# Second block of a two-layer graph attention kernel: where weight pieces are split, the first head's rows, and the last head's first chunk

## What was changed

In the second block (a) ScalarE splits an elu's two weight pieces behind that elu and no longer ahead of it, and the pieces of every third chunk are split at step 5 of the next weight pass; (b) the rows of the first head (scores and maxima) are spread to all partitions by small matmuls and evacuated from PSUM, where a store and a broadcast load did it, and the features of the first two heads are spread over the first weight pass; (c) the last head's first chunk is multiplied tile by tile together with its z pass, and the elu of the third head's last chunk stands inside that weight pass, in another buffer; (d) the last layer's first load of h1 is issued ahead of its late weights. In the first block the seventh head's output stays in SBUF, and in both last layers the high halves of the first weight tile are multiplied ahead of its low half.

```diff
-        h_out = {HA - 1: h_last[0], HA + KB - 2: h_last[1], HA + KB - 1: h_last[0]}
+        h_out = {HA - 2: hl_out[:, :, :], HA - 1: h_last[0], HA + KB - 2: h_last[1], HA + KB - 1: h_last[0]}
...
+        BESIDE_W = 5
+        ELU_W = HA + KB - CC - 1
+        BESIDE_FIRST = [range(5 + t, 6 + t) for t in range(7)] + [range(12, 18), range(18, 20)]
+
+        def late_of(n):
+
+            return LATE_AT[n - HA] if (n - HA) % CC != CC - 2 else range(0)
...
-            def load_h1t(slots, scratch, nk, total, d0):
+            def load_first(slots, scratch, nk, total):
 
                 h1_in_dram(pool, total)
                 pool.dma_start(slots[0][:, 0:nk], scratch[0, :, 0:nk]).then_inc(h1t_in[0], 16)
+
+            def load_rest(slots, scratch, nk, total, d0):
+
                 pool.wait_ge(ul_done, total)
...
-            load_h1t(h1t_a, h1s_0, HA - 1, HA, D1)
+            load_first(h1t_a, h1s_0, HA - 2, HA)
+            load_rest(h1t_a, h1s_0, HA - 2, HA, D1)
...
+            pool.wait_ge(ul_done, ELU_W + 1)
             arows(2, arow, as2_1.rearrange("h c -> (h c)"), ad2_1.rearrange("h c -> (h c)"), (lin_done, D2 + HB * T))
             for i in range(2):
                 pool.wait_ge(late_stored[i], 16 * KB)
+            pool.wait_ge(lo_done, T * HL[G2])
             for k, n, view in w2b_early:
                 pool.dma_start(view, w2b_s[:, k:k + n]).then_inc(w2b_in[0], 16)
+            load_first(h1t_b, h1s_1, KB - 2, HA + KB)
             for k, n, view, tiles in W2B_LATE:
                 pool.wait_ge(a_used, T * HA + (T - 1) * HL[G2 - 1] + tiles)
                 pool.dma_start(view, w2b_s[:, k:k + n]).then_inc(w2b_in[1], 16)
-            load_h1t(h1t_b, h1s_1, KB - 2, HA + KB, D3)
+            load_rest(h1t_b, h1s_1, KB - 2, HA + KB, D3)
...
             store_rows(G1, 2, 1)
-            load_as(G1)
             late_io(LATE[0])
             late_io(LATE[1])
-            row_of_m(G1, lambda: store_rows(G1 + 2, 2, 2))
+            store_rows(G1 + 2, 2, 2)
...
+                        pe.wait_ge(hi_done, q0 + 1)
+                        for d in range(4):
+                            tile(0, d, out_of(g, d), True, False, ((0, 0), (0, 1)))
                     pe.wait_ge(lo_done, q0 + t + 1)
                     for d in range(4):
-                        last = tile(t, d, out_of(g, d), t == 0, t == T - 1)
+                        if t == 0:
+                            tile(0, d, out_of(g, d), False, False, ((1, 0),))
+                            continue
+                        last = tile(t, d, out_of(g, d), False, t == T - 1)
                         if t == T - 1:
                             last.then_inc(o_done, 1)
                 for d in range(4, T):
...
                     turn_scores(G1, 2, 2)
+                    spread_row(al_src[0:P, G1, :], (3, 4, 5), PIECES)
                 if t >= 2:
                     pe.wait_ge(al1_used, T + t - 1)
                 pair_scores(1, t, PS[0:P, t % 2, 0:4])
+                if t == 4:
+                    pe.wait_ge(alt_used, 2)
+                    pe.wait_ge(al1_used, T + 5)
+                    pe.wait_ge(m_done, G1 + 1)
+                    pe.wait_ge(spread_used, spreads(G1, 3))
+                    spread_row(pcol[0:P, 0, :], (3, 4, 5), PIECES)
+                    spread_row(pcol[0:P, 1, :], (0, 1, 2), PIECES)
+                    pe.wait_ge(spread_used_v, spreads(G1, 6) // 2)
             head_features(1, 0)
             pe.wait_ge(al1_used, 2 * T)
-            pe.wait_ge(alt_used, 2)
             turn_scores(G1 + 2, 2, 2)
-            turn_m(G1, 3)
-            for t in range(1, T + 5):
+            for t in range(1, T + 2):
                 if t < T:
                     head_features(1, t)
-                if t >= 5:
-                    if t == 5:
+                if t >= 2:
+                    if t == 2:
                         pe.wait_ge(alt_used, 3)
-                        pe.wait_ge(mt_used, rows(G1))
-                    chunk(0, -1, t - 5)
-                    chunk(0, 0, t - 5)
+                        pe.wait_ge(spread_used, spreads(G1, 6))
+                    chunk(0, -1, t - 2)
+                    chunk(0, 0, t - 2)
             for k in range(HB):
-                for c1 in range(0 if k else 1, CC):
+                joint = k in (0, HB - 1)
+                for c1 in range(1 if joint else 0, CC):
                     for t in range(T):
-                        if (c1 == 0 and t == 7) if k else (c1 == 1 and t == 2):
+                        if (c1 == 1 and t == 2) if joint else (c1 == 0 and t == 7):
                             turn_z(HA + k, 0)
-                        if c1 == 1 and (1 <= t < 4 if k else 5 <= t < 8):
-                            spread_z(HA + k, t - (1 if k else 5))
+                        if c1 == 1 and (5 <= t < 8 if joint else 1 <= t < 4):
+                            spread_z(HA + k, t - (5 if joint else 1))
                         if c1 == 1 and t == (6 if k else 9) and k + 1 < HB:
                             turn_m(G1 + k + 1)
                         chunk(k, c1, t)
...
                             head_features(k + 2, t)
                         if t >= 1:
                             chunk(k + 1, -1, t - 1)
+                            if k + 2 == HB:
+                                chunk(k + 1, 0, t - 1)
             second_layer(G2, 2, D3, 128, KB, h1t_b, w2b)
 
         def a_free(eng, g, t):
...
+        def elu_in(n, at):
+
+            return (wf[:, 0:N], wf[:, N:2 * N]) if n == ELU_W else (ring[:, at, :], ring[:, at + 1, :])
+
         def out_free(eng, n):
...
+
+                k, t = i // T, i % T
+                head_high(k, t)
+                if i == 0:
                     scores_out(2, 1, 2)
-                scores_in(1, t, PS[0:P, t % 2, 0:4])
-                if t in (3, 7):
-                    split_jobs(LATE[t // 4])
-            head_high(1, 0)
-            scores_out(2, 2, 2)
-            m_out(G1, 3)
-            weights_of(G1, lambda t: head_high(1, t + 1) if t + 1 < T else None)
+                    row_out_of(G1, 0, as_b, PIECES, (3, 4, 5))
+                if k == 0:
+                    scores_in(1, t, PS[0:P, t % 2, 0:4])
+                if i == T:
+                    scores_out(2, 2, 2)
+                if i in (3, 7):
+                    split_jobs(LATE[i // 4])
+
+            for i in range(5):
+                first_features(i)
+            row_out_of(G1, 3, p_b[:, 0, :], PIECES, (3, 4, 5))
+
+            def beside_first(t):
+                for i in BESIDE_FIRST[t] if t < len(BESIDE_FIRST) else ():
+                    first_features(i)
+
+            weights_of(G1, beside_first)
 
...
-                split_jobs(LATE_AT[n - HA])
                 elu_exp(n, 128, n, 0)
                 elu_high(n, 128, 0)
+                split_jobs(late_of(n))
                 act.wait_ge(ul_done, n + 1)
 
             for k in range(HB):
                 n = HA + k * CC
-                if k >= 1:
+                if k >= 1 and n - 1 != ELU_W:
                     elu(n - 1)
                 act.wait_ge(z_done, k + 1)
                 sums_out(slice(0, 1), 3 * (5 * k % 2))
                 z_out(HA + k, 128, range(3))
                 elu(n)
-                if k + 1 < HB:
+                if 1 <= k + 1 < HB:
                     m_out(G1 + k + 1)
                 for c in range(1, CC - 1):
                     elu(n + c)
+
+                def beside(t):
+                    if t >= LAG and k + 2 < HB:
+                        head_high(k + 2, t - LAG)
+                    if t == BESIDE_W:
+                        split_jobs(LATE_AT[k * CC + CC - 2])
+                    if k + 2 == HB and t == 5:
+                        elu_exp(ELU_W, 128, ELU_W, 0)
+                    if k + 2 == HB and t == 7:
+                        elu_high(ELU_W, 128, 0)
+                        split_jobs(late_of(ELU_W))
+
                 if k + 1 < HB:
-                    weights_of(G1 + k + 1, lambda t: head_high(k + 2, t - LAG) if t >= LAG and k + 2 < HB else None)
+                    weights_of(G1 + k + 1, beside)
             elu(HA + KB - 1)
             second_layer(G2, 2 + HB, D3)
...
-                    dve.wait_ge(asb_in, 16 * rows(g))
+                    if g == G1:
+                        dve.wait_ge(spread_used, spreads(g, 3))
+                    else:
+                        dve.wait_ge(asb_in, 16 * rows(g))
                     row_maxima(mx, as_0 if g < HA else as_b, junk, 0, N, midway)
...
+            def second_row(g):
+
+                for i, (bank, (c, w)) in enumerate(zip((0, 1, 2), PIECES)):
+                    dve.wait_ge(spread_done, spread(g, 6 + i + 1))
+                    nc.vector.tensor_copy(p_b[0:P, 1, c:c + w], PS[0:P, bank, 0:w]).then_inc(spread_used_v, 1)
...
+                split_jobs(late_of(n))
+
+            head_low(0, 0)
+            maxima(G1, lambda t: head_low(0, (t + 2) // 4) if t in (2, 6) else None)
+            head_low(0, 3)
```

(106 more changed lines are left out.)

## The program it belongs to

```python
def gat_layer(x, src, dst, W, a_src, a_dst, b, heads, d_out, concat):
    h = (x @ W).reshape(N, heads, d_out)
    as_n = einsum('nhd,hd->nh', h, a_src)
    ad_n = einsum('nhd,hd->nh', h, a_dst)
    e = leaky_relu(as_n[src] + ad_n[dst], 0.2)
    ex = exp(e - segment_max(e, dst)[dst])
    alpha = ex / (segment_sum(ex, dst)[dst] + 1e-16)
    return segment_sum(alpha * h[src], dst) (+ mean over heads if not concat) + b
# N = 1250 nodes, 20000 edges and a loop at each node (second block), 768 features
x = layernorm(x + gat(elu(gat(x, 8 heads of 96)), 1 head of 768))
x = layernorm(x + gat(elu(gat(x, 4 heads of 512)), 1 head of 768))
```

## Where the time went without the edit

| what | value |
|---|---|
| median of 3 runs | 1833.71 us (1833.21 to 1836.44) |
| the profiled execution | 1829.33 us, span 1827.4 us |
| PE busy | 1437.8 us, 79% of the span |
| DVE busy | 1232.0 us, 67% |
| ACT busy | 566.7 us, 31% |
| mean granted clock of PE | 0.883 |

### One profiled run, no edit

How to read it: one execution, slowest core, us unless ns; L and a number is a source line. 1 busy time by engine, 2 the same in 40 slices (tenths; PEclk the granted TensorE clock), 3 DMA queues, 4 the chain that set the end, 5 groups by cost and what they waited for, 6 DMA issues and landing times.

```text
span 1827.4 us, 20793 instructions
## 1 busy us (share of the span) xinstructions
PE 1437.8 (79%) x7551; PEld 983.3 (54%) x7551; DVE 1232.0 (67%) x1803; ACT 566.7 (31%) x721; POOL 86.1 (5%) x156
## 2 busy tenths in 40 slices
PE   6898924555555789868989699699897797999697
PEld 3666712332222347756866355355453355888586
DVE  7789849999999766887435573964965731113874
ACT  3244412433343531142012333533534531000420
POOL 6000000000000000000001000000000001000000
PEclk9999967787777779978989899799898698999799
DMA  3245211111111144303334224346336255110032
GB/s 109 57 127 168 77 45 47 38 51 52 52 52 38 38 98 125 107 35 98 108 125 119 85 74 99 75 113 104 86 59 125 24 62 197 60 57 23 0 99 79
DMA packets 98903, 145.78 MB, mean 80 GB/s; under 512 B 55822, under 2 KB 73030, under 8 KB 96104
## 3 DMA queue, kind: packets, MB, share of 16 engines
q1 hardware_dynamic: 87956, 84.97, 19.3%
q0 software_dynamic: 10864, 59.67, 10.6%
HBM read 105.65 MB, written 38.96 MB: 79 GB/s over the span
## 4 chain that ended last, share of the span: by engine, by line
PE 54%; DVE 25%; DMA 7%; issue 6%; ACT 5%; SPq 1%; DVEq 1%; POOL 0%; ACTq 0%; POOLq 0%
PE PS L693 15%; PE PS L877 11%; PE PS L696 7%; DVE ring L1391 7%; PE PS L792 6%; PE PS L949 5%; PE PS L734 4%; DVE ring L1439 3%; DVE areg L1454 3%; DMA stage<-in_L_gnn_W 2%; DVE ring L1454 2%; DMA p_b<-p_rows 1%; DVE hl_out L1496 1%; PE PS L816 1%; DVE ring L1489 1%
## 5 line engine op out<-in xcount | busy, mean ns | idle before, releaser
L949 PE MATMUL PS<-areg,hreg 125*128 125x375 f16 (+1 forms) x1440 | 262.0, 340 | 1.6 <-DVE ring L1482 1.5
L792 PE MATMUL PS<-areg,hreg 125*128 125x375 f32 (+1 forms) x480 | 211.3, 593 | 64.5 <-DVE areg L1454 64.5
L1093 ACT ACTIVATE ring<-ring,al_low 125x1250 f32<-125x1250 f32 x140 | 187.1, 1336 | 178.5 <-DVE ring L1439 177.2
L1439 DVE SCALAR_TENSOR_TENSOR ring<-p_b,al_rest 125x1250 f32<-125x1250 f32 x140 | 211.2, 1517 | 26.8 <-DMA p_b<-p_rows 24.7
L877 PE MATMUL PS<-hreg,areg 125*125 125x385 f16 (+1 forms) x1200 | 207.1, 335 | 19.0 <-DVE areg L1461 19.0
L949 PEld LDWEIGHTS PS<-areg,hreg 125*128 125x128 f16 x1440 | 140.5, 98 | 116.4 <-DVE ring L1482 2.3
L877 PEld LDWEIGHTS PS<-hreg,areg 125*125 125x125 f16 x1200 | 167.2, 140 | 57.0 <-issue 19.4
L792 PEld LDWEIGHTS PS<-areg,hreg 125*128 125x128 f32 x480 | 99.6, 217 | 157.3 <-issue 88.7
L1528 DVE CUSTOM_DVE_ANT_0 wbuf<-PS,wbuf 125x768 bf16<-125x768 f32 x40 | 36.7, 955 | 143.9 <-ACT hreg L1198 117.4
L1454 DVE SCALAR_TENSOR_TENSOR areg<-ring,counts 125x1250 f32<-125x1250 f32 x80 | 116.5, 1456 | 14.6 <-ACT ring L1093 14.6
L1391 DVE CUSTOM_DVE_ANT_0 ring<-wbuf,nomask 125x1250 bf16<-125x1250 f32 x80 | 111.1, 1457 | 18.4 <-DMA wbuf<-as_rows 18.2
(11 more groups left out here) (195 smaller groups left out, 2016.1 us busy)
## 6 DMA issues: line engine op xcount, KB each, us to landing
xt<-x1t POOLq DMA_DIRECT2D x40, 375.0 KB, 3.4
p_b<-p_rows SPq DMA_DIRECT2D x12, 1220.7 KB
hreg<-in_L_gnn_W SPq DMA_DIRECT2D x48, 256.0 KB, 4.8
h1s<-hl_out SPq DMA_DIRECT2D x28, 312.5 KB, 7.2
ring<-h1s POOLq DMA_DIRECT2D x10, 875.0 KB, 4.9
stage<-in_L_gnn_W SPq DMA_DIRECT2D x32, 192.0 KB, 6.7
w2b_s<-arow SPq DMA_DIRECT2D x32, 192.0 KB, 7.5
wbuf<-as_rows SPq DMA_DIRECT2D x8, 610.4 KB
```

The lines of the kernel that those rows point to most:

```text
L792: last = nc.tensor.matmul(PS[:, bank + q, 0:w], h0[0:P, t, g, :], a32[0:P, t, c:c + w], start=t == 0, stop=t == T - 1)
L949: last = nc.tensor.matmul(PS[:, bank + q, 0:w], lhs, ahl[0:P, l, t, c:c + w], start=t == 0 and i == 0, stop=t == T - 1 and i == len(terms) ...
L1093: nc.scalar.activation(ring[0:P, j % 2, :], ring[0:P, j % 2, :], ACT.Exp, bias=al_low[0:P, g % 2, t:t + 1]).then_inc(exp_done, 1)
L1439: nc.vector.scalar_tensor_tensor(out=ring[0:P, j % 2, :], in0=p_b[0:P, 0, :], scalar=al_rest[0:P, g % 2, t:t + 1], in1=p_b[0:P, 1, :], op0 ...
```

## A guess before measuring

TensorE was taken to set the second block's pace, with 75.4 us of waits to win. Terms: two heads 24, first head 7, last head 12, last layer 5, first block 7, sum 55 us, so 1779 us, range 1760 to 1803.

## On the chip

The kernel now needs 2.3% less time.

| kernel | median | range, runs | ratio to the kernel before on the same chip, 95% interval |
|---|---|---|---|
| before | 1833.46 us | 1831.79 to 1836.44, 4 | 1 |
| changed | 1791.57 us | 1788.90 to 1796.74, 4 | 0.9773 (0.9747 to 0.9800) |

The change saves 41.9 us. The profiled executions have spans of 1827.4 and 1787.1 us.

A forecast was written before the change was run, and what follows sets the result against it.

The forecast's parts named there:

- the largest term: Second block, two heads: splits moved behind the elu let piece loads pass under it; 12 us each, 24 us.
- Middle heads: Second block, two heads: each wins its TensorE gap, up to 11.7 us, and some clock; 12 us each.
- the weights would start about 20 us earlier: Middle heads: with loads under the elu, the next head's weights start about 20 us earlier, overlapping the old head's last chunk.
- Last head: Second block: chunk 0, about 16 us, fits into VectorE's weight pass; elu and splits lengthen the pass; net 12 us.
- Last layer: Second block: first h1 load no longer queues behind all weights; wins 5 of TensorE's 12.7 us wait.
- First head: Second block: row spread through memory and 14.5 us wait go; small matmuls and late areg tiles return half; 7 us.
- First block and high halves: First block: h1 load of 7.62 us starts earlier, and high halves multiply first; 7 us in all.
- The way to a slower kernel: Loads stall in-order weight passes, 12.6 us in each of three heads, eating the gain: 1840 us; chance of slower 0.04.

## Looking back

### Why the prediction came out as it did

The forecast was 1779 us (1760 to 1803), 55 us less; 1791.6 us was measured, 41.9 us less. The direction and the cause of the largest term were right. The sizes of the terms were not, and the time lies in the range in part by luck: three terms were too high, two of them by all of their size; one was too low by more than half, and one gain had no term. Errors of both signs cancelled in part. The profiles of the two kernels give:

| stretch of the profile | forecast gain, us | measured, us |
|---|---|---|
| first block, and the last layer from its first matmul | 7 | 2.3 and 2.8 |
| first head, from the first features to the first elu | 7 | 0.3 |
| from the first head's first elu to the second's, and on to the third's | 24 | 7.8 and 7.6 |
| the third head's elus | no term | 7.0 |
| last head, from its weight pass to its first elu | 12 | -0.7 |
| from there to the last layer's first matmul | 5 | 13.3 |
| sum | 55 | 40.3 between the two spans |

**The main cause: the weight pieces.** ScalarE, which works in order, waited for a 192 KB piece ahead of nearly every elu of the kernel before: 73.0 us in 14 waits between 1090 and 1540 us.

```profile
ACT arow L1051 <- DMA stage<-in_L_gnn_W: 73.0, 14, 12.0
```

With the split behind the elu the load passes under it, and this line is gone from the view. Moving the splits alone took the kernel before to 0.9849 of its time (28 us less); putting them back in the changed kernel left it at 0.9917, against 0.9773 and 0.9749, two measurements, with them moved. So this one part makes 1.4 to 1.7 points of the 2.3 to 2.5 gained. It shows in TensorE's idle time in the second block: 77.9 us before, 61.0 us with the splits moved alone, 42.9 us with everything, 61.0 us with everything but the splits.

**Middle heads, 12 us each.** Mechanism right, size too high: 7.8 and 7.6 us. The step that failed was that the weights would start about 20 us earlier; in the second head they start 46.1 us behind the head's first elu before and 38.4 us after. The two waits for pieces (9.2 and 12.0 us on ScalarE) do not add up, since the third elu cannot start before TensorE has its chunk ready, 26.9 us behind the first elu in the changed kernel, against 27.4 us before. The first wait was hidden behind TensorE, and only the second one, inside the third elu, was there to be won. Of that, 4.3 us came back as a wait for the store of the previous output from the only buffer. With a second buffer the weights started 35.6 us behind the first elu, and the head took 119.5 us, 10.3 us less than before, with TensorE busy 92.8 of 93.3 us in its elus and pass. That TensorE is the bound behind all waits was right. The third head's elus, for which the sum had no term, gained 7.0 us in the same way.

**Last head, net 12 us for hiding a chunk in VectorE's pass.** This step was wrong. With the joint chunk and the elu in the pass undone, the kernel took 1788.16 us, ratio 0.9783, not measurably different. From the start of the last weight pass to the first elu of the last head it took 70.3 us before and 71.0 us after; with this part undone it took 72.4 us, and 115.0 us instead of 113.1 us up to the last layer. The chunk does go into the pass: TensorE is busy 27.95 us in it instead of 17.77. But up to its last weight tile the pass grew from 42.3 to 48.8 us (43.7 us with this part undone, so that most of the growth is the elu), and from that tile to the first elu it took 22.2 us instead of 28.0: a chunk put at some 16 us won 5.8 us there, since the elu also needs z summed, turned and spread, which waits for the last tile. Nor did the last layer start earlier for it. From the first elu to its first matmul it took 42.1 us with this part and 42.6 us without, by the chain elu, last pieces split, stored and loaded; work taken off TensorE became a wait of 5.8 us ahead of the last layer.

**Last layer, 5 us for the h1 load.** Too low: from the first elu of the last head to the layer's first matmul it took 55.5 us before and 42.1 us after. With the load put back behind the late weights it took 48.6 us, so 6.5 us are the load's (5.2 by a second profile of the changed kernel, with 43.4 us). The rest, some 7 us, is in good part the splits', for which this term had nothing: with the splits moved alone the stretch took 52.4 us, and with only the splits put back 46.7 us.

**First head, 7 us.** This step failed too: 0.3 us. The row spread through memory and the 14.5 us wait went, as predicted. But the small matmuls that replace it gave back all and not half of it: there are sixty, and they took 7.1 us of TensorE, and the wait for the late weight tiles took another 7.4 us. The small matmuls of the changed kernel:

```profile
951.39 2.39 PE L778 MATMUL PS<-ident,al 125*128 125x125 f32 x20
...
974.80 4.70 PE L778 MATMUL PS<-ident,pcol 125*128 125x125 f32 x40 [0.31 <-issue]
```

The last weight tile of this head is ready 131.1 us behind the first features in both kernels.

**First block and high halves, 7 us.** 2.3 us up to the second block and 2.8 us from the first matmul of the last layer on. The first of the two is no clearer than the scatter: the second block starts between 942.5 and 947.8 us in the six profiles with this part, at 946.7 and 948.0 us in the two without it. From the first matmul of the second block's last layer to the end it takes 294.6 to 297.1 us with it and 298.5 and 298.6 us without. The h1 load of 7.62 us was read from the chain as if TensorE stood behind it; it sat idle for 0.2 us there. What went was an idle stretch of 5.4 us at the start of the first block's last layer, of which 2.2 us returned as a wait for the load.

**The way to a slower kernel**, in-order weight passes stalled by the pieces, did not occur: the weight pass behind the second head's elus is 57.2 us with pieces in it and 56.9 us without.

### What to carry to other kernels

When a wait is taken out of an in-order chain, look for what the chain meets next (here TensorE's next chunk, and then the one output buffer), and price the gain by that: two waits in a row need not add up. Filling a hole in the busiest engine wins little if the stage's end is set by a chain that starts after the hole; follow that chain to the stage's last wait before counting the work moved. A transfer in the chain of waits is worth no more than the idle time that the bounding engine has in front of it. And what replaces a transfer is paid on the engine that does it: the sixty small matmuls cost TensorE 7.1 us.

### What the runs showed of the hardware

The issue of a store took twenty times as long as usual close behind a broadcast on its queue. SyncE's issues in the changed kernel (start us, us, engine, line, operation):

```profile
1237.87 0.27 SPq L539 DMA_DIRECT2D p_b<-p_rows  x1
1238.18 0.38 SPq L546 DMA_DIRECT2D h1s<-hl_out  x1
1239.61 7.41 SPq L549 DMA_DIRECT2D h1s<-hl_out  x1
```

The issue of an h1 store took 0.36 to 0.39 us elsewhere in these heads. Behind the 1220.7 KB broadcast p_b the first store was issued in 0.38 us, but the second took 7.41 us, and it landed 14.48 us after its issue began, against 9.31 us for the same store of the elu before. In all three heads with such a broadcast, in the kernel before as in the changed one, the issue of the second store ended 9.1 to 9.5 us after that of the broadcast began: it took 6.75 to 8.19 us where it began 1 to 2.5 us behind the broadcast, and 1.8 to 2.0 us where it began over 7 us behind it. The Trainium skill ("DMA: Bandwidth & Descriptors", Issuing engines are not separate DMA queues) says that transfers issued by different engines still run, interleaved, on the same 16 engines. No run here issues the store from another engine, so whether that would shorten the issue is open.

TensorE's granted clock was lower where it had gaps: in the last weight pass before, with 17.77 us of work in 40 us, 0.51 of full speed was granted, about the lower of its levels of 1.2 and 2.4 GHz; in the weight pass behind the second head's elus it rose from 0.91 to 1.00 as the idle time fell from 8 to 2.7 us.
